# Routed experts in two layers: the split of x ahead of the next expert's weight pieces, and one slot fewer per layer

**Profile.** How to read it: one execution, slowest core, us unless ns; L and a number is a source line. 1 busy time by engine, 2 the same in 40 slices (tenths; PEclk the granted TensorE clock), 3 DMA queues, 4 the chain that set the end, 5 groups by cost and what they waited for, 6 DMA issues and landing times.

```text
span 1425.2 us, 21381 instructions
## 1 busy us (share of the span) xinstructions
PE 1104.3 (77%) x6029; PEld 1002.9 (70%) x6030; DVE 954.0 (67%) x1201; ACT 444.6 (31%) x718; POOL 590.0 (41%) x412
## 2 busy tenths in 40 slices
PE   0077878878969888878826989997868898999761
PEld 0076867768858877767715889886768788998750
DVE  7979797984747766777783968665845545334651
ACT  3112222221133432343342222221134544334451
POOL 6745454540017666646651533210023434334442
PEclk9999898988989999989956999998989999999885
DMA  6301111111255534364635111011155766445773
GB/s 203 117 30 37 45 45 37 37 33 43 78 178 134 142 68 75 69 183 74 187 59 203 45 45 45 31 38 37 54 199 131 224 154 184 78 84 129 224 199 45
DMA packets 49427, 143.32 MB, mean 101 GB/s; under 512 B 7216, under 2 KB 7216, under 8 KB 49328
## 3 DMA queue, kind: packets, MB, share of 16 engines
q0 software_dynamic: 21824, 53.49, 18.8%
q1 hardware_dynamic: 27504, 88.73, 18.1%
HBM read 102.09 MB, written 40.11 MB: 100 GB/s over the span
## 4 chain that ended last, share of the span: by engine, by line
PE 48%; DVE 29%; issue 9%; DMA 5%; DVEq 4%; ACT 2%; ACTq 1%; POOL 1%; SPq 0%; POOLq 0%
PE h L1102 10%; PE h L1103 9%; PE h L1104 9%; DVE rec L699 5%; DVE bwd L687 5%; PE Y L1122 4%; PE Y L1118 4%; PE Y L1119 4%; DVE fwd L686 3%; DMA out_x<-yb,slot_i 3%; DMA x_d<-yb,slot_i 2%; DVE w_lo L737 2%; PE GT L1110 2%; PE LG L1090 2%; DVE rec L697 2%
## 5 line engine op out<-in xcount | busy, mean ns | idle before, releaser
L1102 PE MATMUL h<-w_hi,xTh 128*128 128x352 f32 x1112 | 401.0, 361 | 66.6 <-DVE w_lo L751 31.4
L1103 PE MATMUL h<-w_lo,xTh 128*128 128x352 f32 x1112 | 385.3, 346 | 0.0
L1104 PE MATMUL h<-w_hi,xTl 128*128 128x352 f32 x1112 | 383.7, 345 | 0.0
L1102 PEld LDWEIGHTS h<-w_hi,xTh 128*128 128x128 f32 x1112 | 233.6, 210 | 77.9 <-issue 69.0
L1103 PEld LDWEIGHTS h<-w_lo,xTh 128*128 128x128 f32 x1112 | 234.0, 210 | 0.0
L1104 PEld LDWEIGHTS h<-w_hi,xTl 128*128 128x128 f32 x1112 | 231.6, 208 | 0.0
L385 POOL DMA_INDIRECT bTs<-base_d,slot_i x86 | 111.1, 1292 | 208.5 <-DVE slot_i L927 180.3
L395 POOL DMA_INDIRECT out_x<-yb,slot_i x46 | 87.8, 1909 | 213.6 <-ACT yb L496 183.2
L732 DVE TENSOR_TENSOR gTl<-GT,gTh 128x384 fp32r<-128x384 f32 x150 | 83.4, 556 | 136.9 <-ACT gTh L478 135.4
L1118 PE MATMUL Y<-w_hi,gTh 128*128 128x512 f32 x417 | 170.1, 408 | 3.0 <-ACT gTh L478 2.4
L1119 PE MATMUL Y<-w_lo,gTh 128*128 128x512 f32 x417 | 164.4, 394 | 0.0
(11 more groups left out here) (161 smaller groups left out, 1677.6 us busy)
## 6 DMA issues: line engine op xcount, KB each, us to landing
raw<-in_wts SPq DMA_DIRECT2D x56, 704.0 KB, 5.3
raw<-in_wts SPq DMA_DIRECT2D x28, 768.0 KB, 6.7
kb<-in_kt POOLq DMA_DIRECT2D x32, 256.0 KB, 3.0
base_d<-yb SPq DMA_DIRECT2D x32, 256.0 KB, 2.0
xacc<-in_x SPq DMA_DIRECT2D x16, 256.0 KB, 6.7
x_d<-xacc SPq DMA_DIRECT2D x16, 256.0 KB, 2.0
xacc<-x_d SPq DMA_DIRECT2D x16, 256.0 KB, 9.6
out_x<-xacc SPq DMA_DIRECT2D x16, 256.0 KB, 2.0
```

The costliest lines, as they stand in the source:

```text
L1102: nc.tensor.matmul(ps_[par][:, 0:F], hi, w_hi[:, at:at + F], start=(c == 0), stop=False)
L1103: nc.tensor.matmul(ps_[par][:, 0:F], hi, w_lo[:, at:at + F], start=False, stop=False)
L1104: last = nc.tensor.matmul(ps_[par][:, 0:F], lo, w_hi[:, at:at + F], start=False, stop=(c == C - 1))
```

**Timings so far.**

| | before |
|---|---|
| time, median of 3 runs | 1434.63 us (1434.5 to 1439.52) |
| profiled execution: time / span | 1427.0 / 1425.2 us |
| PE busy | 1104.3 us (77%) |
| DVE busy | 954.0 us (67%) |
| ACT busy | 444.6 us (31%) |
| POOL busy | 590.0 us (41%) |
| chain: PE / DVE / issue / DMA | 48% / 29% / 9% / 5% |
| DVE w_lo L751, 60 instructions | 102.6 us, mean 1712 ns |
| POOL scatters L395, 40 and 46 | 68.6 and 87.8 us |

**Task.**

```python
def _L0_ffn_ref(x, gate_w, router_bias, W1, W3, W2, sw1, sw3, sw2):
    scores = sigmoid(x @ gate_w.T)
    _, idx = top_k(scores + router_bias, 2)          # 2048 tokens, 2 experts each
    gate_full = normalised scores at idx
    h1 = einsum('td,edh->eth', X, W1)                # D = 512, H = 352
    h3 = einsum('td,edh->eth', X, W3)
    y = einsum('eth,ehd->etd', silu(h1) * h3, W2)
    return einsum('etd,te->td', y, gate_full) + shared(X)

x = x + _L0_ffn_ref(_L0_cond_ref(x, f, f, w, u, cond), ...)
x = x + _L1_ffn_ref(_L1_cond_ref(x, f, f, w, u, cond), ...)   # 14 experts, softmax scores
```

**Change tried.** The number of slots falls to what the rounded-up counts of tiles can reach at most (39 and 45 for 40 and 46). In `slot` the second up piece of an expert moves to the start of the following slot, the x split of slot s+2 comes ahead of the down piece and of the first up piece, and the loops are adapted to odd numbers of slots.

```diff
-SLOTS = tuple(N * K // P + e for e in EXPERTS)
+SLOTS = tuple((N * K + (P - 1) * e) // P for e in EXPERTS)
...
 # ScalarE, slot
                     split_g(s + u0)
+                    split_w(l, s, UP_PIECES[1:], here)
+                    if up:
+                        tanh(s + (u0 + 1), 1 - par)
+                    if ahead:
+                        split_slot(l, s + 2, par)
                     split_w(l, s, DOWN_PIECES, here)
                     if up:
-                        tanh(s + (u0 + 1), 1 - par)
                         split_w(l, s + 1, UP_PIECES[:1], next_one)
-                    if ahead:
-                        split_slot(l, s + 2, par)
-                    if up:
-                        split_w(l, s + 1, UP_PIECES[1:], next_one)
                     copy_y(l, s, par, first)
 
-                split_w(l, 0, UP_PIECES, changed(0))
+                split_w(l, 0, UP_PIECES[:1], changed(0))
...
 # VectorE, slot
                     split_g(s + u0)
-                    split_w(l, s, DOWN_PIECES, here)
+                    split_w(l, s, UP_PIECES[1:], here)
                     for part in mid:
                         wkv_part(n, first, q, part)
                     gate(s + (u0 + 1), 1 - par)
-                    split_w(l, s + 1, UP_PIECES[:1], next_one)
                     if not (isinstance(s, int) and s + 2 >= NS):
                         split_slot(l, s + 2, par)
-                    split_w(l, s + 1, UP_PIECES[1:], next_one)
+                    split_w(l, s, DOWN_PIECES, here)
+                    split_w(l, s + 1, UP_PIECES[:1], next_one)
                     for part in end:
                         wkv_part(n, first, q, part)
...
 # TensorE, transpose_slot
-                pe.wait_ge(xs_in[at], (s - at) * (16 // AHEAD_X) + (16 + 16 * (l * SLOTS[0] // AHEAD_X)))
+                pe.wait_ge(xs_in[at], (s - at) * (16 // AHEAD_X) + (16 + 16 * l * len(range(at, SLOTS[0], AHEAD_X))))
```

More of the change, by code:

```diff
@@ L42 @@
 AHEAD_X = 4
-SLOT_UNITS = (NT * 2 + EXPERTS[0] - 4) // 4
+SLOT_UNITS = (SLOTS[0] - 3) // 4
 SLOT_ROUNDS = SLOT_UNITS // 2
@@ L632, in _ @@
                     for k in range(4):
-                        slot(2 + 8 * SLOT_ROUNDS + k, k % 2)
+                        s = 2 + 8 * SLOT_ROUNDS + k
+                        slot(s, k % 2, up=s + 1 < NS, ahead=s + 2 < NS)
                         if k == 0:
@@ L639, in _ @@
                 if l:
-                    with act.Fori(done // 2, NS // 2 - 1) as i:
+                    rounds = (NS - 2 - done) // 2
+                    with act.Fori(0, rounds) as i:
                         for k in range(2):
-                            slot(i * 2 + k, k)
-                slot(NS - 2, 0, ahead=False)
-                slot(NS - 1, 1, up=False, ahead=False)
+                            slot(i * 2 + (done + k), k)
+                    done += 2 * rounds
+                for s in range(done, NS):
+                    slot(s, s % 2, up=s + 1 < NS, ahead=s + 2 < NS)
         @block.vector
@@ L1059, in _ @@
                 else:
-                    rounds = NS // 2 - 2
+                    rounds = (NS - 4) // 2
                     with dve.Fori(0, rounds) as i:
@@ L1065, in _ @@
                     leave(rounds, 2)
-                slot(NS - 2, 0)
+                    for s in range(2 + 2 * rounds, NS - 1):
+                        slot(s, s % 2)
                 split_g(NS - 1 + u0)
-                split_w(l, NS - 1, DOWN_PIECES, changed(NS - 1))
+                split_w(l, NS - 1, (*UP_PIECES[1:], *DOWN_PIECES), changed(NS - 1))
         @block.tensor
```

**Effect.** The edit cost 0.93% of the run time.

The changed kernel takes 1449.44 us (median of 14 runs, 1441.78 to 1451.61) against 1434.72 us (median of 14 runs of the kernel before). The ratio is 1.0093, 95% interval 1.0077 to 1.0109: it is 0.9% slower. It took 14.7 us more. The forecast of 1443 us was 8.3 us above the same 1434.7 us; the time lies inside the forecast range of 1421 to 1461 us.

A forecast was written before the change was run, and what follows sets the result against it. TensorE was taken as the bound in both layers' slots, and the one-at-a-time scatter-add chain behind the last filled slot. 1434.6 - 11 (slots) - 15 (x) + 34 (late piece) = 1443 us, range 1421 to 1461.

The forecast's parts named there:

- those 9 places: Waits for the last up piece where a single-tile expert needs the next expert at once: 9 times, 31.4 us before.
- The price of one late piece: At single-tile experts, the up product starts 3.8 us later behind the moved second up piece; 9 x 3.8 = 34 us added.
- The gain of x ahead of the pieces: Split of x waits for no weight piece, so first products start sooner: 15 us of TensorE's 29.4 us xTl waits gained.
- Two scatter turns: One empty slot per layer removed from the end of the scatter-add chain: 2 x 5.4 = 11 us gone.
- an unnamed part of the wait for xTl: Part of the 29.4 us is layer 0's WKV work on VectorE, which stays; no size given.

**Why the prediction was right, and where its terms were not.**

**The main cause.** The kernel became 14.7 us slower because the second up piece of the next expert moved behind the rounding of gTh into the following slot. Where an expert has a single tile, the next expert's up product comes at once and cannot start before that piece is split. With this piece alone put back behind the first one, the changed kernel took 1427.85 us in place of 1449.44: 21.6 us, more than the whole loss. (That edit also joined the two conditional blocks of the up pieces, which run when the expert changes, into one; what this saves was not measured apart.) With this piece alone made late, in the old order with 39 and 45 slots and with as many conditional blocks, the kernel took 1454.65 us where it takes 1418.06 without. TensorE's waits for w_lo were 31.4 us before and 54.4 us after, in 9 waits both times.

**The direction and the mechanism were right.** The prediction said that in those 9 places the piece would stand behind xTh, the first piece, the copy of Y and gTh. The trace shows this order: copy of Y at 1350.22, gTh at 1350.79, the piece at 1351.42, start of the product at 1355.12.

**The price of one late piece.** It was put at 3.8 us (the prediction's own times, 1338.1 less 1334.37, give 3.7), 34 us in all. The waits for w_lo grew by 23.0 us over 9, which is 2.6 us each: by 2.6 to 4.3 us in six of them, and by 3.0 us together in the other three. So the price was nearly right where the case was the one described, and not all nine were. Between two single-tile experts in a row the product came 4.1 us later (15.44 us apart in place of 11.36). The cost in time went beyond the waits for w_lo: 36.6 us when the piece alone was late in the old order, 21.6 us with x and the down piece moved too. The forecast of 34 us lay between the two. Part of what lies beyond those waits is a lower clock. With the piece alone late, layer 1's slots took 34 us more than without: 22.8 us of waits, and 11.2 us more of busy time for the same matmuls (286.4 us at a clock of 0.92 in place of 275.2 us at 0.96).

**The gain of x ahead of the pieces was the step that failed.** The prediction took 15 us of the 29.4 us of waits for xTl as gained. The waits did fall, by 18.6 us, but no such time came of it. With x ahead and the two other pieces in their old places the kernel took 1428.4 us, 10.3 us above the 1418.06 us of the kernel in which only the number of slots is changed. The wait went to other tiles: compared with that kernel, TensorE waited 15.5 us less for xTl, 5.9 us more for w_lo and 17.3 us more for g. At a single-tile expert the second up piece was whole 6.06 us after g and not 4.97 us: the old order rounds the first up piece while x is still being transposed, and the new one lets ScalarE stand for 2.04 us. The rest goes with a lower clock: in layer 1's slots PE was busy 284.0 us at 0.93 with x ahead, and 275.2 and 277.9 us at 0.96 and 0.95 in two profiles without. Only where the second piece is late anyway did the new places of x and the down piece gain something: 5.2 us (1454.65 less 1449.44), a third of the forecast.

**The slots.** Two scatter turns of 5.4 us were forecast, 11 us. Fewer slots were worth 15.9 us by comparison of 1434.7 with 1418.8 (the mean of the two medians with only the slots changed, 1418.06 and 1419.52) in the old order, and 11.9 us in the new one (1461.37 less 1449.44). The traces show the two turns: from the last up product to the last scatter, the two layers together took 11.2 and 10.3 us less than before. What gave the rest in the old order stays open. In those two profiles layer 1's slots ran at a higher clock, 0.96 and 0.95 against 0.93, with PE busy 275.2 and 277.9 us in place of 284.6 us for the same matmuls. Over the whole kernel the clock was 0.899 to 0.906 in nine runs, against 0.893 to 0.903 in the 27 runs of the kernel before that stood beside them, and why is not shown. But layer 0's slots took 8.4 and 3.3 us longer than before; and against the kernel before that ran beside them, the gains were 16.2 and 14.0 us, the second with an interval of 7 to 16 us.

**The sum.** Forecast were -11 - 15 + 34 = +8 us. Measured step by step, starting from 1434.7: -16 for the slots, +9 for x and the down piece in their new places (1427.85 less 1418.8), +22 for the second up piece, together +15. Taken in the other order, the second piece first, it is -16, +36 and -5: the terms depend on each other, and the forecast's 34 us was nearer by this path. By either path the gain for x was put too high, by 24 or by 10 us. That the forecast still missed by only 6.4 us is in part luck: by the first path a gain of x that was 24 us too large was set off by a price of the piece 12 us too high and a gain of the slots 5 us too small.

**Layer 0.** VectorE also does parts of the WKV there, and the wait changed its place: in the slots TensorE waited 18.1 us for xTl and 15.6 us for g before, 7.1 and 27.9 us after. The prediction had left an unnamed part of the wait for xTl to this work as one that stays; it did not stay with xTl but came back as a wait for g. From the first slot's rounding of x to the last scatter the layer took 345.5 us before and 345.4 us after, one slot less. With only the number of slots changed it took 347.9 and 342.8 us in two profiles, so the traces do not settle whether the order cost anything in this layer.

**What to carry to other kernels.**

When two engines run fixed lists of steps, find the case in which a result is needed soonest (here an expert with one tile), and order the steps by that case; the common case does not show the cost. A wait that falls in the profile is a gain only if the waits for the engine's other results do not grow: sum all waits of the bounding engine in the stretch, and look at its busy time for the same work too. Parts of one change that act on the same wait need not add up: here the same move cost 9 us beside one order and gained 5 us beside another. And a step that seems to stand in the way may be filling time in which its engine waits for its input anyway, as the first up piece did here.

**What the runs showed of the hardware.**

TensorE's granted clock differed between these kernels. For the same 38 filled slots of layer 1 it was, in one profile each, 0.93 before, 0.96 and 0.95 with only the slots changed, 0.93 with x ahead as well, 0.92 with only the second piece late and 0.90 with the whole change, and PE was busy 284.6, 275.2, 277.9, 284.0, 286.4 and 288.8 us. In the whole change all seven waits for w_lo in this stretch (4.9 to 7.4 us) were followed by up matmuls 0.29 us apart, and later ones were 0.16 us apart, which is the 1.2 and the 2.4 GHz level. With only the slots changed, the wait of 4.1 us was followed by the slow ones too, but of the twelve waits of 1.6 to 3.5 us eleven were followed by matmuls 0.16 us apart, some of which slowed down soon after. The Trainium skill, "TensorE: Matmul & The Clock Gate", Part 1, states that an idle array falls to 1.2 GHz, the default. The trace agrees for the longer waits: a wait there cost more than its own length. But the sum of the waits does not rank the clocks: the kernel before and the one with only the slots changed waited 38.2 and 38.7 us and had 0.93 and 0.96, and the one with only the second piece late waited 61.5 us and had 0.92, where the whole change waited 57.1 us and had 0.90.

GpSimd's scatter-adds at the end of layer 1 follow each other 5.4 us apart with nothing in the slot. From the start of the last up product to the start of the last scatter it was 46.6 us with 46 slots and 43.3, 41.4 and 42.2 us with 45 (the change, and only the slots changed, twice). An empty slot is not free as long as it keeps its scatter.
